# Second chunk's routing and gating moved to later tiles, and three single instructions moved, in a mixture-of-experts, attention, mixture-of-experts kernel

### Which function is being tuned?

```python
def moe(x):                      # x: (4096, 128); 8 experts, FF 512, top 2
    probs = softmax(x @ Wr)
    top_v, top_i = top_k(probs, 2)
    gates = top_v / top_v.sum(-1)
    cw = sum(gates * one_hot(top_i))
    out = 0
    for e in range(8):
        out += cw[:, e] * (relu(x @ W1[e] + b1[e]) @ W2[e] + b2[e])
    return out
x = x + 0.5 * moe(layernorm(x))
x = x + attention(layernorm(x))  # causal, 16 heads of 64, 4 key heads
x = x + 0.5 * moe(layernorm(x))
```

### What was edited?

The second chunk's routing is put at tiles 21 to 31 of the first chunk and 0 to 2 of the second, one stage a tile. Its experts are gated at tiles 8, 11, 14, 17, 20, 23, 27, 31 (before: 3, 7, 11, 15, 19, 23, 27, 31). The four pieces that finish attention's first query tile move by one step. The exponential of every routing moves on ScalarE from stage 4 to stage 7. The subtraction that reduces the rest of expert 0's first weights moves on VectorE behind the residue of the first transposed tile.

```diff
-LATE_GATES = (0, 0, 0, 7)
+LATE_GATES = (0, 5, 0, 7)
 ROUTES = (...
-          [C0 + 16, C0 + 16, C0 + 17, C0 + 17, C0 + 18, C0 + 19, C0 + 19, C0 + 20, C0 + 21, C0 + 21, C0 + 22, C0 + 23, C0 + 23,
-            C0 + 24],
+          [C0 + 21, C0 + 22, C0 + 23, C0 + 24, C0 + 25, C0 + 26, C0 + 27, C0 + 28, C0 + 29, C0 + 30, C0 + 31, C1, C1 + 1,
+            C1 + 2],
-FINISH = ([STEP_AT + 11, STEP_AT + 13, STEP_AT + 13, STEP_AT + 14],
+FINISH = ([STEP_AT + 12, STEP_AT + 14, STEP_AT + 14, STEP_AT + 15],
 # act_follow
-                elif what == "route" and x[1] == 4:
+                elif what == "route" and x[1] == 7:
 # dve_weights
                 nc.vector.tensor_tensor(now.w[0][e][1][:, FIRST], w1_raw(0)[:, FIRST], now.w[0][e][0][:, FIRST].bitcast(F32),
                                         ALU.subtract).then_inc(first_lower, 1)
-                reduce_w1(dve, nc.vector, 0, REST)
                 return
 # dve_other_weights
         def dve_other_weights(dve):

+            reduce_w1(dve, nc.vector, 0, REST)
             dve.wait_ge(w1_upper, 1)
```

### What did one profiled run look like?

One profiled execution on the slowest core, in us unless ns is written; L12 is line 12 of the kernel. 1 busy time (PEld: TensorE's weight loads), 2 busy tenths in 40 slices (PEclk: granted clock), 3 DMA queues, 4 the chain that ended last, 5 costly groups with the idle time before them and its releaser, 6 DMA issues.

```text
span 316.2 us, 5074 instructions; the slowest of 8 cores (313.3 to 316.2 us)
## 1 busy us (share of the span) xinstructions
PE 297.9 (94%) x1638; PEld 232.8 (74%) x1638; DVE 238.8 (76%) x594; ACT 195.1 (62%) x404; POOL 145.0 (46%) x140
## 2 busy tenths in 40 slices
PE   8879998999999989889899999998999999999995
PEld 5557785887887866466677777766776669999994
DVE  4679899879788897987778878803548538898674
ACT  2545654363775433589558866799879875565451
POOL 2455655461111125522446865888556741361032
PEclk9999999999999999999799999999999999999999
DMA  4993513630206201103000300000000040001600
GB/s 151 277 309 87 180 38 67 182 98 1 69 0 147 54 0 37 30 4 66 1 2 0 69 0 1 2 2 0 2 1 2 21 113 4 0 2 27 127 0 19
DMA packets 11098, 17.35 MB, mean 55 GB/s; under 512 B 2048, under 2 KB 6592, under 8 KB 10816
## 3 DMA queue, kind: packets, MB, share of 16 engines
q1 hardware_dynamic: 10080, 16.58, 19.7%
q10 hardware_dynamic: 992, 0.44, 0.5%
HBM read 14.56 MB, written 0.33 MB: 47 GB/s over the span
## 4 chain that ended last, share of the span: by engine, by line
PE 60%; DVE 18%; ACT 10%; issue 4%; DMA 3%; POOL 3%; SPq 1%; POOLq 0%; ACTq 0%; DVEq 0%
PE ps L969 5%; PE ps L974 5%; PE ps L970 5%; PE ps L1157 4%; DVE h_lo_f L844 4%; PE ps L1044 4%; PE ps L1188 4%; PE ps L1192 4%; PE ps L1189 4%; PE ps L1130 4%; PE ps L1158 4%; PE ps L1132 4%; PE ps L1131 4%; DVE ps L796 3%; DMA w_last_f<-in_w_last 3%
## 5 line engine op out<-in xcount | busy, mean ns | idle before, releaser
L505 POOL TENSOR_TENSOR probs_lo<-probs,probs_hi 128x512 fp32r<-128x512 f32 (+1 forms) x69 | 80.3, 1174 | 52.8 <-ACT probs_hi L590 26.7
L578 ACT ACTIVATE h_hi_f<-ps 128x512 fp32r<-128x512 f32 (+1 forms) x128 | 61.9, 490 | 63.8 <-PE ps L974 63.4
L844 DVE SCALAR_TENSOR_TENSOR h_lo_f<-ps,h_hi_f 128x512 fp32r<-128x512 f32 (+1 forms) x128 | 69.5, 551 | 16.2 <-ACT h_hi_f L578 15.8
L589 ACT ACTIVATE probs<-ps 128x512 f32<-128x512 f32 x80 | 44.8, 560 | 27.3 <-PE ps L1162 12.6
L590 ACT ACTIVATE probs_hi<-ps 128x512 fp32r<-128x512 f32 x80 | 44.7, 559 | 0.0
L796 DVE CUSTOM_DVE_ANT_0 ps<-ps,mask_q 128x512 f32<-128x512 f32 (+1 forms) x64 | 39.5, 652 | 3.8 <-PE ps L1044 3.6
L1044 PE MATMUL ps<-k_twice,q_both 128*128 128x512 f32 (+1 forms) x96 | 30.8, 395 | 1.6 <-DVE neg_max L796 0.9
L1157 PE MATMUL ps<-q_both,k_twice 128*128 128x512 f32 x80 | 30.6, 383 | 1.4 <-ACT probs_hi L590 1.3
L1188 PE MATMUL ps<-probs_hi,v_hi 128*66 128x512 f32 x80 | 31.3, 391 | 0.0
L928 POOL TENSOR_TENSOR acc_f<-acc_f,shared 128x512 f32<-128x512 f32 x10 | 13.2, 1319 | 38.3 <-DVE shared L864 38.3
L1158 PE MATMUL ps<-q_max,k_low 65*128 65x512 f32 x80 | 30.0, 375 | 0.0
(11 more groups left out here) (212 smaller groups left out, 714.8 us busy)
## 6 DMA issues: line engine op xcount, KB each, us to landing
gate_all<-gate_rows SPq DMA_DIRECT2D x8, 512.0 KB, 5.9
w_later<-in_w SPq DMA_DIRECT2D x8, 256.0 KB, 7.7
q_max<-q_both SPq DMA_DIRECT2D x4, 512.0 KB, 4.7
gate_all<-gate_rows SPq DMA_DIRECT2D x8, 256.0 KB, 6.9
raw<-in_w SPq DMA_DIRECT2D x7, 256.0 KB, 7.6
w_last_f<-in_w_last SPq DMA_DIRECT2D x7, 256.0 KB, 9.6
raw<-in_wq SPq DMA_DIRECT2D x1, 512.0 KB, 6.3
shared<-in_wo SPq DMA_DIRECT2D x1, 512.0 KB, 3.7
```

The source lines that it names most:

```text
L505: ops.tensor_tensor(now.probs_lo[:, n % ATT_LAG, some], now.probs[:, n % ATT_LAG, some], now.probs_hi[:, n % ATT_RING, some].bitcast(F32), ...
L578: nc.scalar.activation(now.h_hi[c // HALVES][:, ring(m), 0:width], hidden_bank(m)[:, 0:width], ACT.Relu).then_inc(relu_done, 1)
L589: nc.scalar.activation(now.probs[:, n % ATT_LAG, some], bank[SCORE_BANKS[n % 2]][:, some], ACT.Exp, scale=SCALE)
L844: nc.vector.scalar_tensor_tensor(out=now.h_lo[c // HALVES][:, ring(m), 0:width], in0=hidden_bank(m)[:, 0:width], scalar=0.0, in1=now.h_hi[ ...
```

### How long did it take before?

| what | value |
|---|---|
| time, median of 3 | 318.95 us (318.36 to 319.01) |
| profiled execution, its own time | 318.45 us |
| its span (slowest core; others from 313.3) | 316.2 us |
| TensorE busy | 297.9 us, 94% |
| VectorE busy | 238.8 us, 76% |
| ScalarE busy | 195.1 us, 62% |
| GpSimd busy | 145.0 us, 46% |
| VectorE busy in 40 to 50 us, in 50 to 60, in 60 to 70 | 9.93, 9.65, 6.75 us |
| load of two experts' gates (512 KB), issue to landing | 4.7 to 6.4 us, median 5.9 |
| the second chunk's gates: store issued, first load issued | 57.42 us, 61.44 us |

### Did it help?

The edit saved 1.3% of the run time.

The changed kernel takes 314.56 us (median of 4 runs) against 318.65 us of the kernel before in the same series: ratio 0.9866, 95% interval 0.9845 to 0.9887, 4.1 us by the medians. The 314.56 us counts one slow execution of 338.97 us, in which the cores of one die ran at a granted clock of 0.84, while the ratio rests on the four others of 314.02 to 314.92 us, whose middle is 314.3 us. The prediction said 317.0 us, 315.4 to 319.2.

The account below looks back on a forecast made before the run. The prediction took TensorE's waits for VectorE's residues and ScalarE's sums as the time to win. Its terms, tiles, gates and finish, summed as 318.95 - 1.4 + 0.1 - 0.7 = 316.95 us; it predicted 317.0 us, 315.4 to 319.2.

Parts of the forecast that it names:

- The finish: Attention's start: TensorE's 1.00 us wait for ScalarE's sums gets filled with scores and values one step later, 0.7 us back.
- The first chunk's tiles: First chunk's later tiles: moving routing stages off VectorE ends TensorE's waits for residues, 1.4 us back of 1.75 us lost.
- collisions with GpSimd: Moved routing stages: small VectorE stages collide with GpSimd (rank's predecessor took 1.27 us), so only 1.4 us counted back.
- The later gates: Second chunk's gates land near 80.3 us, VectorE stands still 0.4 us before expert 0's gating, 0.1 us lost.
- slack of 0.7 us: At the late gating: the keys' product wants the transposed tile only about 0.7 us after VectorE has it.
- The strong way to a slower time: Gates land at 82.6 us after a 4.0 us store-to-load, TensorE stands 2.2 us; slower by over 0.2% had chance 0.13.
- Start of the kernel: Moving the first weights' reduction behind the first residue falls into a stretch with later waits for weights: 0.

### Why was the prediction right in direction and wrong in size?

The main cause of the measured 4.1 us is two gains of nearly the same size, one at attention's first finish and one in the first chunk's later tiles. With the first finish moved alone the kernel took 316.42 us against 318.91 us, 2.5 us less; with routing and late gating moved alone it took 316.52 us, 2.4 us less. The first is a wait of 1.28 us from start to start and, on about half of the cores, 1.55 us of lower TensorE clock behind it; the second is 2.1 us of waits for VectorE in six tiles. The prediction saw a quarter of the first and more than half of the second.

**The finish (predicted: 0.7 us back). This is the step that failed.** The prediction took the row's 1.00 us wait of TensorE for ScalarE's sums and kept 0.7 us of it, since the scores that fill it still lean on ScalarE. The whole gap came back, 1.28 us from attention's step 8 to its step 16 on cores whose clock had not fallen (19.50 to 18.22 us). More than that was missed: on four of eight cores the granted clock of TensorE fell to 0.50, 1.2 GHz, right behind the wait, which cost them 1.55 us more (21.05 against 19.50 us), and the slowest core sets the time. The trace of the kernel before showed it, as a 7 in the page's clock row and a granted clock of 0.83 in the stretch from 150 to 160 us, and it stands in no term of the sum. In the three profiled kernels with the wait the clock fell there on 15 of 24 cores, in the three without it on none of 24, though the finish's sixteen small products run in all six. The rival, that it is gone only because all work ahead came earlier, falls twice: with the work ahead where it was, the finish's move alone took it away; with the work ahead earlier but the finish at its old step, it was back on six cores and the kernel took 317.11 us. The wait is not the only place of such a fall: with the finish moved alone, two cores fell to 0.50 near 130 us, at attention's start, which cost them 0.5 us. That a clock has the two levels and that idle time leads to the lower one is what the Trainium skill says under "TensorE: Matmul & The Clock Gate", "What's actually happening". The trace agrees on the two levels, 0.50 and 1.00, and on the order, the fall coming behind a wait, but TensorE was idle for only about 1 us of the 2 us before it, and nine cores with the same wait kept 1.00. It also shows a third value, 0.81, for some 6 us on four cores of the changed kernel.

**The first chunk's tiles (predicted: 1.4 us back of 1.75).** The place and the direction were right, the size too small: 2.4 us. The tiles came back to full pace entirely, 10.47 to 8.34 us from tile 20 to 26 is 2.13 us, and the second chunk gave 0.17 us, save on four cores that lost 0.5 to 0.6 us there at a granted clock of 0.81. The prediction had counted only three tiles from 49.21 us, although those from 46 us were slow too, and took 0.35 us off for collisions with GpSimd. It also gave a wrong reason, that the stages go to tiles where VectorE has idle time: VectorE was busy for all of 50 to 60 us afterwards, against 9.65 us before. The collisions did come (two stages took 1.28 and 1.14 us in the new place). TensorE did not feel them, because VectorE entered the stretch without a backlog: the residue for which a hidden tile waits was done 1.07 to 1.95 us ahead of it, and only 0.05 to 0.15 us ahead for the late tiles of the kernel before.

**The later gates (predicted: 0.1 us lost, 2.2 us if they land late).** Right in size: store to load took 1.98 us, VectorE stood 0.00 to 0.78 us on the eight cores, TensorE did not wait. By the prediction's own slack of 0.7 us, a stand of 0.4 us would have cost nothing and one of 2.7 us would have cost 2.0 us. The strong way to a slower time rested on the 4.0 us from store to load of the old place, which did not come back in the new one.

**Start of the kernel (predicted: 0).** Open. The move of the reduction put a wait of 1.12 us ahead of the second tile, in place of one of 0.01 to 1.57 us ahead of the first tile's last product, and on 4 of 8 cores of the changed kernel the granted clock was 0.50 behind it; but by tile 20 the cores stand where they stand without the move (46.96 and 46.95 us on average). With the reduction put back the change gained 5.1 us by its ratio, against 4.3 us with it, within their intervals. The moved exponential was not tried alone.

**The sum.** 2.5 and 2.4 us make 4.9 us; the change with the reduction put back gains 5.1 us and the change itself 4.1 to 4.3 us. The intervals are 0.7 to 0.8 us each way, so the 0.6 us or so between is not resolved; the reduction's move and the clock of 0.81 on four cores are only candidates for it. The range was too narrow because it held only errors of the waits' size, and none for a clock that differs among the cores.

### What carries over to other kernels?

A wait of 1 us in TensorE's stream may cost more than 1 us: look at the granted clock of the few microseconds behind it, on every core, and price the stretch by the same products at either clock before deciding what filling the gap is worth. The device time is that of the slowest core, so what happens on four of eight cores counts in full. When small vector instructions are moved off a saturated stretch, price the whole shortfall of TensorE against its full pace (all tiles that start late). A collision in the new place costs something only if it uses up TensorE's lead, so look at how far ahead VectorE's results are done and at the backlog with which it enters the stretch, not at its busy share.

### What did the runs show of the hardware that was not expected?

In three kernels with the same wait of 1.00 us (0.98 to 1.01 us on all 24 cores that have it), the granted clock fell on 15 cores and stayed on 9, cores of one execution among both. What decides it on a single core was not tried. Where it fell, products of 512 columns started 0.42 us apart in place of 0.23 us for about 3 us, 1.55 us in all; near 130 us, at attention's start, such a fall cost 0.5 us on each of the two cores that had it with the finish moved alone. A clock row of forty slices shows it as a single 7.

With all eight cores at work the granted clock was 1.00 for nearly all of the span. Only in the profiled execution of the changed kernel was it 0.81, from about 55 to 60 us on the four cores of one die together, and near 23 us on two of them; from 55 to 60 us products of 512 columns started 0.26 us apart, and these cores took 63.30 to 63.44 us from the first chunk's tile 26 to the second's end, against 62.63 to 62.66 us on the other die.
